# Rebuilding the head of a four-layer kernel: masks, constant rows, first splits and counts moved between engines

## The chip, the cores and the metric

The kernel runs on one core of a Trainium2 chip. The core has five engines with a queue of instructions each: PE (matrix multiply, into PSUM), DVE (vector), ACT (scalar functions and copies), POOL (elementwise work too) and SP, which here only issues transfers. They run side by side and wait for each other through semaphores. The metric is the time of one execution on the device in microseconds, the median over runs; a profiled execution gives a trace, whose span runs from the first to the last instruction.

## The reference

Four layers are applied to `x` of shape (8, 256, 256), each added to its input. Layers 0 and 1 are attention with 16 heads of 16 features, layer 2 a matrix chosen by category, layer 3 a small adapter with a layer norm. What the change touches lies in layers 0 and 1:

```python
# layer 0: queries from seq2 (f), keys and values from seq1 (x), and one key of each token for itself
query, key = seq2 + b_self, concat([seq1 + b_prev, seq2 + b_self], 1)
score_prev = einsum('bhqd,bhkd->bhqk', q, k[:, :, :l1]) * SCALE
mask = arange(l1)[None, :] < seq_len1[:, None]
score_prev = where(mask[:, None, None, :], score_prev, -inf)
score = concatenate([score_prev, score_self], -1); weights = softmax(score)
# layer 1: use_sparse by batch: attention over 32 listed keys per query, or dense with a bias
idx = prior_indices[:Ss]                  # (256, 32), with a mask of valid entries
sparse_out = softmax(where(index_mask, Q.Kg * scale, -inf)) . Vg
out = where(use_sparse, sparse_out, dense_out)
```

## The kernel before

The eight batches go through a software pipeline of turns (-1 to 9). A turn has a phase X, with the row maxima of layer 0 and the exponentials of layer 1, and a phase Y, with the maxima of layer 1 and the exponentials of layer 0. Phases overlap different batches: turn -1 holds only the first projections, turn 0 has no layer 1, turns 2 to 7 hold all parts. Turns 2 to 6 are one loop on every engine, the others are written out.

A phase is a list of 26 steps. Tables (lines 66 to 92) give for each piece of work the step at which it stands in the queue of its engine: FILLS for PE's products into the two work banks of PSUM, TAKES for their readers on ACT and DVE, MAX_STEPS and EXP_STEPS for the 16 heads' scores by rows (for the maxima) and by keys (for the exponentials), SUM_STEPS and COPY_STEPS for weights times values, SPLITS and STEP_OF for the rest. There is no time in them: they fix only the order on each engine, and semaphores do the rest. Three banks of PSUM take row scores, so PE runs at most three heads ahead of DVE's maxima.

To multiply f32 scores in bf16, q and k are split in three bf16 parts: ACT writes the high part (`split_hi`), `split_rest` (L356) subtracts it, ACT writes the middle part, `split_lo` (L362) the low one. In layer 0 POOL does split_rest and split_lo, in layer 1 DVE. SP then copies the parts into `q_stack` and `k_stack` with six, four and two transfers (L402), plus one of `mask_rows` (L414): PE's first scores (L542) wait for all 13. The stacks also have constant rows, which POOL fills at the start (L1184 to L1189).

Before the first turn: SP loads tokens, weights and small inputs. PE transposes f and x, multiplies the bias columns by the weights (`setup_first`, L509), then makes q and k (L492). DVE computes the head biases (`head_biases`), the masks of all eight batches on one partition (`key_masks`), the index list (`list_index`) and starts `count_listed` (L907, L909): 32 counts, each of two instructions, that find how often each key is listed for each query. The counts are needed in phase X of turn 1 (`countT`). Five stand before turn -1's phase Y, seven ahead of phase X of turn 0, one each at steps 0 to 19 of its phase Y. ACT waits for the head biases (`setup_taken`) before anything else, and its q and k copies (L755) add them. In phase Y of turn -1 and later turns DVE takes the self products (`l0_self_k`, `l0_self_qT`, L1026 to L1035); the maxima of layer 0 are `max_rows` (L940), and `split_max` prepares them for PE's transpose `l0_maxT` (L663), which ACT copies and sends to q_stack. PE's scores by keys (L554) wait for that.

## Time and profile before

| | us |
|---|---|
| median of 3 runs | 593.62 |
| lowest, highest | 590.34, 595.15 |
| the profiled execution's own time | 595.28 |
| its span | 593.5 |
| busy DVE, PE, ACT, POOL | 435.7, 490.2, 265.6, 206.7 |

The page gives busy time by engine over the whole span; the timeline lists the instructions in order of time, with the idle time of the engine ahead of each and what ended it. A row that merges several instructions (x14) gives the start of the first and the time to the end of the last. SPq and ACTq are transfers as they are issued; the mean granted TensorE clock of this execution is 0.928.

### The profile page before, as it was taken

How to read it: one execution, taken by the hardware profiler on the slowest of the kernel's cores; microseconds unless marked ns; L12 is line 12 of the kernel's file. 1: busy time of each engine (PE TensorE's matmuls, PEld its weight loads, DVE VectorE, ACT ScalarE, POOL GpSimd, SP SyncE). 2: the span in 40 equal slices, each digit the busy share in tenths (PEclk: the TensorE clock that was granted, in tenths of full speed). 3: DMA queues.
4: the chain of work that ended last, by engine and by line, in shares of the span. 5: the costliest groups of instructions: out<-in, count | busy, mean ns of one | idle time of the engine just before them, and what ended most of it. 6: DMA issues, size and time to landing. Idle time of an engine off the chain costs nothing. (4 is left out here: it accounts for less than half of the span.)

```text
span 593.5 us, 11027 instructions
## 1 busy us (share of the span) xinstructions
PE 490.2 (83%) x3342; PEld 323.0 (54%) x3342; DVE 435.7 (73%) x1166; ACT 265.6 (45%) x490; POOL 206.7 (35%) x168
## 2 busy tenths in 40 slices
PE   4729867979899989998999899998999897947774
PEld 4505445646466656665666566665666455525242
DVE  4999298587939893898489847885789777568732
ACT  1201803734574456546563647264826552611520
POOL 9800210133715381329232923274326502002002
PEclk9855978979999989999999999999999998989777
DMA  6220053033303160305231421133122300130200
GB/s 185 81 63 2 2 141 89 20 108 91 90 20 108 28 162 26 107 19 132 64 93 33 115 81 54 54 106 108 36 72 72 108 2 20 54 108 0 57 18 18
DMA packets 48720, 40.80 MB, mean 69 GB/s; under 512 B 9395, under 2 KB 48692, under 8 KB 48692
## 3 DMA queue, kind: packets, MB, share of 16 engines
q1 hardware_dynamic: 47876, 40.06, 24.5%
q10 hardware_dynamic: 816, 0.39, 0.2%
q8 instruction: 14, 0.23, 0.2%
q14 instruction: 14, 0.11, 0.1%
HBM read 12.72 MB, written 2.10 MB: 25 GB/s over the span
## 5 line engine op out<-in xcount | busy, mean ns | idle before, releaser
L790 ACT ACTIVATE weights<-ps_exp 128x512 f32<-128x512 f32 x256 | 142.6, 598 | 67.2 <-PE ps_exp L554 57.0
L947 DVE CUSTOM_DVE_ANT_0 ps_max<-ps_max,max_bias 128x256 f32<-128x256 f32 x256 | 101.4, 453 | 69.8 <-PE ps_max L542 69.6
L542 PE MATMUL ps_max<-k_stack,q_stack 97*128 97x256 bf16 x512 | 98.1, 291 | 24.0 <-DVE rowmax L940 10.6
L1201 POOL TENSOR_TENSOR weights<-weights,key_w 128x512 f32<-128x512 f32 x60 | 93.5, 1585 | 53.3 <-ACT weights L790 53.2
L554 PE MATMUL ps_exp<-q_stack,k_stack 100*128 100x256 bf16 x512 | 92.5, 277 | 7.4 <-DMA q_stack<-maxT 5.7
L574 PE MATMUL ps_sum<-weights,vals 128*32 128x256 f32 x1024 | 70.0, 392 | 19.2 <-DVE weights L978 12.3
L940 DVE TENSOR_REDUCE rowmax<-ps_max 128x2 f32<-128x512 f32 x128 | 80.4, 680 | 7.5 <-PE ps_max L542 7.5
L542 PEld LDWEIGHTS ps_max<-k_stack,q_stack 97*128 97x128 bf16 x512 | 45.7, 101 | 63.0 <-DVE rowmax L940 20.5
L554 PEld LDWEIGHTS ps_exp<-q_stack,k_stack 100*128 100x128 bf16 x512 | 48.2, 99 | 37.5 <-issue 9.0
L978 DVE TENSOR_TENSOR weights<-weights,key_w 128x512 f32<-128x512 f32 x68 | 64.2, 987 | 2.9 <-ACT weights L790 2.9
L552 PE MATMUL ps_exp<-unlistedT,gate_exp 128*128 128x512 bf16 x128 | 51.1, 399 | 13.0 <-issue 6.7
L574 PEld LDWEIGHTS ps_sum<-weights,vals 128*32 128x32 f32 x1024 | 27.8, 110 | 45.5 <-issue 9.7
L755 ACT ACTIVATE qk<-ps_work,b_heads 128x256 f32<-128x256 f32 x64 | 26.8, 472 | 38.7 <-PE ps_work L492 38.7
L356 POOL TENSOR_TENSOR rest<-qk,parts 128x1024 f32<-128x1024 f32 x8 | 17.1, 2132 | 75.9 <-ACT parts L731 75.9
L500 PE MATMUL ps_work<-w,fT 128*128 128x256 f32 x128 | 35.2, 423 | 4.7 <-DVE x L1048 3.3
L1232 POOL TENSOR_TENSOR self_wv<-self_v,self_w 128x128 f32<-128x128 f32 x32 | 12.8, 432 | 73.4 <-ACT self_w L818 73.4
L747 ACT ACTIVATE attnT<-ps_work 128x512 f32<-128x512 f32 x16 | 9.6, 597 | 61.8 <-PE ps_work L478 61.0
L947 DVE DVE_READ_ACCUMULATOR2_ANT rowmax<- 128x1 f32 x256 | 35.9, 140 | 0.0
L492 PE MATMUL ps_work<-attnT,w 128*128 128x256 f32 x128 | 33.5, 408 | 1.6 <-ACT attnT L747 0.9
L760 ACT ACTIVATE vals<-ps_work 128x512 f32<-128x512 f32 x16 | 9.6, 597 | 56.2 <-PE ps_work L500 56.2
L795 ACT ACTIVATE sums<-ps_sum 128x512 f32<-128x512 f32 x32 | 19.2, 599 | 29.3 <-PE ps_sum L574 29.3
L500 PEld LDWEIGHTS ps_work<-w,fT 128*128 128x128 f32 x128 | 25.2, 207 | 12.3 <-DVE x L1048 4.2
(138 smaller groups left out, 755.0 us busy)
## 6 DMA issues: line engine op xcount, KB each, us to landing
q_stack<-parts SPq DMA_DIRECT2D x96, 128.0 KB, 2.4
k_stack<-parts SPq DMA_DIRECT2D x96, 128.0 KB, 2.4
f_in<-in_fside_BxSxS SPq DMA_DIRECT2D x8, 256.0 KB, 4.2
x_in<-in_x SPq DMA_DIRECT2D x8, 256.0 KB, 4.4
wc<-in_L_cond_W SPq DMA_DIRECT2D x8, 256.0 KB, 2.7
out<-x SPq DMA_DIRECT2D x8, 256.0 KB, 2.2
w<-in_w_all SPq DMA_DIRECT2D x2, 512.0 KB, 5.2
w<-in_w_all SPq DMA_DIRECT2D x1, 1024.0 KB, 7.5
```

Of the source, the lines that this page charges most:

```text
L492: last = mm(dst[:, blk * S:(blk + 1) * S], w[:, c, blk * P:(blk + 1) * P], srcT[:, c, :], start=(c == 0), stop=(c == ND - 1))
L500: last = mm(dst[:, k * D:(k + 1) * D], srcT[:, c, k * P:(k + 1) * P], w[:, c, :], start=(c == 0), stop=(c == ND - 1))
L542: last = mm(dst[:, k * S:(k + 1) * S], q_stack[layer][0:ROWS_MAX, at, k * P:(k + 1) * P], k_stack[layer][0:ROWS_MAX, at, :], start=True, s ...
L552: mm(dst, gate_exp[:], unlistedT[:].rearrange("p t s -> p (t s)"), start=True, stop=False)
L554: last = mm(dst[:, k * S:(k + 1) * S], k_stack[layer][0:ROWS_EXP, at, k * P:(k + 1) * P], q_stack[layer][0:ROWS_EXP, at, :], start=not lay ...
L574: last = mm(ps_sum[j * STRIP:(j + 1) * STRIP, (g % 2) * S:(g % 2 + 1) * S], vals[layer][:, k, e, :], weights[:, e % RING, k * S:(k + 1) * ...
L755: last = op(qk[layer][:, which, cols_], bank(name)[:, cols_], ACT.Identity, bias=b_heads[:, layer, which, blk:blk + 1], scale=SCALE if whi ...
L790: op(weights[:, e % RING, :], ps_exp[:, e % 2, :], ACT.Exp).then_inc(exp_done, 1)
L940: v.tensor_reduce(rowmax[0][:, :, slot(e):slot(e) + 1], ps_max[:, e % MAX_BANKS, :].rearrange("p (t s) -> p t s", t=NT), AX.X, ALU.max).th ...
L947: last = v.tensor_tensor_reduce(scores, scores, max_bias[:, k, :], 1.0, MAX_START, ALU.add, ALU.max, rowmax[1][:, k, slot(e):slot(e) + 1])
L978: v.tensor_tensor(wt, wt, key_w[:], ALU.mult).then_inc(weighted_dve, 1)
L1201: g.tensor_tensor(wt, wt, key_w[:], ALU.mult).then_inc(weighted_pool, 1)
```

## The change

- Masks: `lens_i` and `lens` get one length per partition, eight partitions; one DVE instruction makes the masks of all batches (`masks`), and a new transfer on SP gathers them into `mask_rows` on one partition. SP waits for the masks ahead of the stacks, and in front of the first mask load for that transfer.
- Loads: the lens and column loads move ahead of the first weights on SP's queue.
- ACT: the wait for `setup_taken` moves from ACT's start to the q and k copies of turn -1.
- Constant rows: filled by DVE (`constant_rows`), two fills for layer 0 first of all, three for layer 1 after the low split.
- First splits: split_rest and split_lo of turn -1 move from POOL to DVE.
- Counts: two, two and two in DVE's head, around the splits; none ahead of phase X of turn 0; one at each of the 26 steps of its phase Y.
- The step tables of both phases are new.

```diff
--- before.py
+++ after.py
@@ -64,30 +64,30 @@
 STEPS = 26
-FILLS = {"X": {"l0_out": 0, "l1_q": 3, "countT": 19, "l1_k": 5, "priorT": 12, "l0_maxT": 17, "l0_self_v": 23,
-               "l0_v": 14},
...
-
-TAKES = {"X": {"l0_out": 0, "l1_q": 4, "l1_k": 5, "priorT": 12, "countT": 19, "l0_v": 17, "l0_maxT": 18,
-               "l0_self_v": 23},
...
-MAX_STEPS = {"X": (0, 1, 1, 1, 4, 4, 5, 6, 7, 8, 8, 8, 8, 11, 13, 13),
+FILLS = {"X": {"l0_out": 0, "priorT": 13, "countT": 19, "l1_k": 5, "l1_q": 4, "l0_maxT": 18, "l0_v": 14,
+               "l0_self_v": 24},
...
+TAKES = {"X": {"l0_out": 0, "l1_q": 4, "l1_k": 5, "priorT": 13, "countT": 19, "l0_v": 18, "l0_maxT": 20,
+               "l0_self_v": 24},
...
+MAX_STEPS = {"X": (0, 0, 1, 1, 4, 4, 5, 6, 6, 6, 7, 7, 8, 9, 10, 11),
              "Y": (2, 3, 4, 5, 6, 6, 7, 9, 10, 11, 12, 14, 15, 16, 18, 20)}
-EXP_STEPS = {"X": (0, 0, 1, 1, 2, 2, 3, 5, 5, 6, 6, 6, 7, 7, 8, 8),
-             "Y": (0, 0, 2, 2, 3, 3, 4, 4, 5, 5, 6, 6, 7, 7, 9, 9)}
-
-SUM_STEPS = {"X": (7, 11, 17, 18), "Y": (3, 5, 8, 10)}
-COPY_STEPS = {"X": (16, 23), "Y": (5, 11)}
+EXP_STEPS = {"X": (0, 0, 1, 2, 2, 2, 3, 5, 5, 6, 6, 7, 7, 7, 9, 10),
+             "Y": (0, 0, 2, 2, 3, 3, 4, 4, 5, 5, 6, 6, 7, 8, 9, 9)}
+
+SUM_STEPS = {"X": (8, 11, 17, 18), "Y": (3, 5, 8, 10)}
+COPY_STEPS = {"X": (18, 24), "Y": (5, 13)}
 SPLIT_MAX = {"X": 13, "Y": 20}
-SPLITS = {"X": (6, 7, 9, 13), "Y": (6, 6, 9, 12)}
-
-STEP_OF = {"dense_w": 8, "key_w": 9, "x_bo": 14, "max_bias": 21, "self_wv": 22, "self_w": 23, "layer_norm": 24,
+SPLITS = {"X": (6, 7, 8, 13), "Y": (6, 7, 9, 12)}
+
+STEP_OF = {"dense_w": 8, "key_w": 9, "x_bo": 11, "max_bias": 22, "self_wv": 22, "self_w": 25, "layer_norm": 24,
            "ln_end": 25}
 WEIGH_LAG = 3
@@ -136,6 +136,8 @@
...
+
+COUNTED_FIRST = 6
 def runs(part, t):
@@ -227,8 +229,8 @@
...
-        lens_i, lens = sb("lens_i", [1, B], I32), sb("lens", [1, B])
-        mask_rows = sb("mask_rows", [1, B, S], BF16)
+        lens_i, lens = sb("lens_i", [B, 1], I32), sb("lens", [B, 1])
+        masks, mask_rows = sb("masks", [B, S], BF16), sb("mask_rows", [1, B, S], BF16)
...
-        mask_f = weights[0:1, 0:B // NT, :].rearrange("p n s -> p (n s)").rearrange("p (b s) -> p b s", b=B)
...
+        mask_rows_loaded = sem("mask_rows_loaded")
...
@@ -384,15 +386,17 @@
                              w_all[first:first + n].rearrange("w (c p) n -> p w c n", p=P)).then_inc(loaded, 16)
             load_tokens(0)
+            sp.dma_start(lens_i[:], seq_len.rearrange("(n a) -> n a", a=1)).then_inc(lens_loaded, 16)
+            sp.dma_start(cols[:], b_cols).then_inc(cols_loaded, 16)
             load_weights(0, 2, w0_qk_loaded)
-            sp.dma_start(cols[:], b_cols).then_inc(cols_loaded, 16)
-            sp.dma_start(lens_i[:], seq_len.rearrange("(a n) -> a n", a=1)).then_inc(lens_loaded, 16)
             sp.dma_start(row[:], b_row).then_inc(row_loaded, 16)
...
             load_weights(2, 2, w0_vo_loaded)
             load_weights(4, 4, w1_loaded)
+            sp.wait_ge(masks_ready, 1)
+            sp.dma_start(mask_rows[:].rearrange("a b s -> a (b s)"), masks[:]).then_inc(mask_rows_loaded, 16)
...
@@ -416,7 +420,7 @@
             load_stacks(Turn(-1), 0, -1)
-            sp.wait_ge(masks_ready, 1)
+            sp.wait_ge(mask_rows_loaded, 16)
             sp.wait_ge(rows_set, 1)
             load_mask(0)
@@ -750,6 +754,8 @@
                     wait_filled(act, t, name)
                     wait(act, part_rest[layer], t.count(lambda i: i - back))
+                    if t.fixed and t.i == -1:
+                        act.wait_ge(setup_taken, 1)
...
-            act.wait_ge(setup_taken, 1)
             phase(Turn(-1), "Y")
             turns(act, turn)
@@ -855,15 +860,21 @@
                 dve.wait_ge(chain_sem, chain[0])
+            def constant_rows(layer):
+
+                v.memset(q_stack[layer][MASK_ROW:MASK_ROW + 1, :, :], 1.0)
+                v.memset(k_stack[layer][MASK_ROW:ROWS_EXP, :, :], -1.0).then_inc(rows_set, 1)
+                if layer:
+                    dve.wait_ge(rows_set, 2)
+                    v.memset(k_stack[1][MASK_ROW:MASK_ROW + 1, :, :], 0.0).then_inc(rows_set, 1)
+
             def key_masks():
                 dve.wait_ge(ident_ready, 1)
+                link(v.tensor_copy(iota_k[:], iota_i[:]))
                 dve.wait_ge(lens_loaded, 16)
-                v.tensor_copy(lens[:], lens_i[:])
-                link(v.tensor_copy(iota_k[:], iota_i[:]))
-                link(v.tensor_tensor(mask_f, iota_k[0:1, :].unsqueeze(1).to_broadcast([1, B, S]),
-                                     lens[:].unsqueeze(2).to_broadcast([1, B, S]), ALU.is_ge))
-                v.tensor_scalar(mask_rows[:], mask_f, MASKED, None, ALU.mult).then_inc(masks_ready, 1)
+                link(v.tensor_copy(lens[:], lens_i[:]))
+                v.tensor_scalar(masks[:], iota_k[0:B, :], lens[:, 0:1], MASKED, ALU.is_ge, ALU.mult).then_inc(masks_ready, 1)
             def head_biases():
...
-                if ph == "X" and t.fixed and t.i == 0:
-                    count_listed(5, 7)
...
@@ -1145,7 +1154,7 @@
...
                     if ph == "Y" and t.fixed and t.i == 0:
-                        count_listed(12 + s, 1)
+                        count_listed(COUNTED_FIRST + s, 1)
...
+            first = Turn(-1)
+            constant_rows(0)
+            key_masks()
             head_biases()
-            key_masks()
             list_index()
-            count_listed(0, 5)
-            phase(Turn(-1), "Y")
+            count_listed(0, 2)
+            split_rest(dve, v, first, 0, -1)
+            count_listed(2, 2)
+            split_lo(dve, v, first, 0, -1)
+            constant_rows(1)
+            count_listed(4, COUNTED_FIRST - 4)
+            phase(first, "Y")
             output_biases()
             turns(dve, turn)
@@ -1181,14 +1197,6 @@
             for layer in range(2):
-                g.memset(q_stack[layer][MASK_ROW:MASK_ROW + 1, :, :], 1.0)
-                g.memset(k_stack[layer][MASK_ROW:ROWS_EXP, :, :], -1.0).then_inc(rows_set, 1)
-                if layer == 0:
-                    pool.wait_ge(rows_set, 1)
-            pool.wait_ge(rows_set, 2)
-            g.memset(k_stack[1][MASK_ROW:MASK_ROW + 1, :, :], 0.0).then_inc(rows_set, 1)
-            pool.wait_ge(rows_set, 3)
-            for layer in range(2):
...
             def phase_y(t):
-                if t.runs("l0_proj"):
+                if t.runs("l0_proj") and not (t.fixed and t.i == -1):
                     split_rest(pool, g, t, 0, -1)
                     split_lo(pool, g, t, 0, -1)
...
-            phase_y(Turn(-1))
             turns(pool, turn)
```

## Rows read from the trace of the kernel before

**Rows 1.** The page, part 1: busy us (share of the span), instructions, by engine.
```profile
PE 490.2 (83%) x3342; PEld 323.0 (54%) x3342; DVE 435.7 (73%) x1166; ACT 265.6 (45%) x490; POOL 206.7 (35%) x168
```

**Rows 2.** The chain of waits that ended last, its earliest piece: start us, us, what.
```profile
583.45 0.04 issue
```

**Rows 3.** Timeline, first 60 us: start, us, engine, line, work, count [idle before <-releaser].
```profile
2.37 3.51 POOL L1184 MEMSET q_stack<- 1x4096 bf16 x1
...
7.28 3.57 PE L509 MATMUL ps_exp<-cols,w 128*128 128x1 f32 x16 [1.49 <-DMA cols<-in_b_cols]
...
12.95 0.60 ACT L747 ACTIVATE fT<-ps_work 128x512 f32<-128x512 f32 x1 [6.65 <-DVE b_heads L877]
...
13.60 3.78 PE L492 MATMUL ps_work<-fT,w 128*128 128x256 f32 x8 [2.75 <-ACT fT L747]
...
17.18 3.13 PE L492 MATMUL ps_work<-xT,w 128*128 128x256 f32 x8
...
19.00 2.18 DVE L866 TENSOR_SCALAR mask_rows<-weights 1x2048 bf16<-1x2048 f32 x1
...
21.27 1.06 ACT L731 ACTIVATE parts<-qk 128x1024 bf16<-128x1024 f32 x1
...
22.35 1.99 SPq L402 DMA_DIRECT2D q_stack<-parts  x3
...
22.84 2.50 DVE L907 TENSOR_SCALAR sums<-iota_k,idx_f 128x256 f32<-128x256 f32 x2
...
30.27 0.63 SPq L414 DMA_DIRECT2D k_stack<-mask_rows  x1
30.78 0.42 DVE L882 COPY b_selfrow<-ps_exp 128x256 f32<-128x256 f32 x1
...
32.22 1.46 PE L542 MATMUL ps_max<-k_stack,q_stack 97*128 97x256 bf16 x6 [6.38 <-DMA k_stack<-mask_rows]
...
33.80 7.15 DVE L909 SCALAR_TENSOR_TENSOR sums<-iota_k,idx_f,sums 128x256 f32<-128x256 f32 x14
...
40.87 9.65 DVE L940 TENSOR_REDUCE rowmax<-ps_max 128x2 f32<-128x512 f32 x16
```

**Rows 4.** Timeline, 74 to 107 us: phase Y of turn 0 and phase X of turn 1.
```profile
74.41 0.17 DVE L998 TENSOR_TENSOR denom<-ps_work,self_w 128x16 f32<-128x16 f32 x1 [11.40 <-PE ps_work L582]
...
77.92 0.42 DVE L1009 TENSOR_TENSOR attn<-attn,recip 128x256 f32<-128x256 f32 x1
...
78.26 5.46 DVE L909 SCALAR_TENSOR_TENSOR sums<-iota_k,idx_f,sums 128x256 f32<-128x256 f32 x12
...
84.08 0.69 DVE L1026 TENSOR_TENSOR self_k<-ps_work,b_selfrow 128x512 f32<-128x512 f32 x1 [0.36 <-PE ps_work L500]
...
86.66 0.68 DVE L940 TENSOR_REDUCE rowmax<-ps_max 128x2 f32<-128x512 f32 x1
...
106.17 0.61 PE L554 MATMUL ps_exp<-q_stack,k_stack 100*128 100x256 bf16 x4 [0.93 <-DMA q_stack<-maxT]
```

**Rows 5.** DVE's instructions by shape, whole span: busy us, mean ns of one | idle before.
```profile
L356 DVE TENSOR_TENSOR rest<-qk,parts 128x1024 f32<-128x1024 f32 x8 | 10.4, 1300 | 9.3 <-ACT parts L731 9.3
L362 DVE TENSOR_TENSOR parts<-rest,parts 128x1024 bf16<-128x1024 f32 x8 | 9.7, 1217 | 0.0
...
L1032 DVE TENSOR_TENSOR self_qk<-ps_work,self_k 128x512 f32<-128x512 f32 x8 | 5.5, 692 | 0.8
...
L1098 DVE TENSOR_SCALAR max_bias<-unlisted,sparse 128x512 f32<-128x512 f32 x8 | 3.8, 479 | 0.0
```

**Rows 6.** Timeline of phase X of a steady turn, 266 to 290 us.
```profile
268.55 1.29 DVE L940 TENSOR_REDUCE rowmax<-ps_max 128x2 f32<-128x512 f32 x2 [1.29 <-PE ps_max L542]
...
275.26 1.33 DVE L356 TENSOR_TENSOR rest<-qk,parts 128x1024 f32<-128x1024 f32 x1 [0.39 <-ACT parts L731]
...
284.49 0.28 PE L663 MATMUL ps_work<-ident_b,max_parts 128*128 128x128 bf16 x2 [0.33 <-DVE max_parts L970]
...
288.44 0.61 PE L554 MATMUL ps_exp<-q_stack,k_stack 100*128 100x256 bf16 x4 [0.74 <-DMA q_stack<-maxT]
```

12 rows, old and new, of tables (FILLS, TAKES) are left out of this document.

## The prediction, made before the result was known

> **What bounds the kernel now.** I read the page first: in the busy shares [rows 1] PE has 83% and DVE 73%, so no engine is full over the whole span and the answer lies in stages. The chain of waits [rows 2] reaches back only to 583.45 us of 593.5, into the tail; it says nothing of the head that the change rebuilds. So I went to the timeline of the first 60 us [rows 3], then to that of 50 to 107 us [rows 4], where the work moved out of the head must land.
>
> Two chains run side by side in the head. The first is bias, projection, split, stacks: PE's small bias products start at 7.28 when the columns land; DVE scales the bias; only then, at 12.95, may ACT copy the fT tile, because its first act is a wait for that bias; the q and k products end at 20.31, the high split at 22.33, and SP then issues 13 transfers without a gap until 30.90. PE's first scores come at 32.22 [rows 3]. The second is DVE's own list: biases, masks, the index list, five counts, the self scores, then seven counts (14 instructions, 33.80 to 40.95), then the first maximum at 40.87 [rows 3]. The scores had been ready 8 us earlier. **The end of the head is set by DVE**, and what is to be asked of each edit is what it does to DVE's list up to that first maximum.
>
> **The change, part by part.**
>
> *Copies free of the bias wait.* ACT takes fT and xT when PE has them, so PE runs its 16 bias products and then q with no gap. The weights' transfer is queued 0.85 us later (behind the lens and column transfers), bounded by 7.28, the start of the bias products now, and 8.1; I take 7.6. Then 7.6 + 3.57 (bias) + 6.71 (q and k, 13.60 to 20.31) = 17.9, and + 2.02 (k copy and high split, 20.31 to 22.33) = 19.9, against 22.33 [rows 3]. SP's 13 issues take 8.55 us (22.35 to 30.90), and PE starts 1.32 later: first scores at 29.8, 2.4 us earlier. The bias wait now stands in front of the q copy, with the k copy and the high split behind it; it is met near 12, three microseconds before q, and costs nothing. If it were late, all of SP's issues would be.
>
> *First splits on DVE instead of POOL.* POOL's two splits make room for nothing on SP's queue: the issues follow each other from 22.35 to 30.90 whatever the splits do [rows 3]. On DVE they cost 1.30 and 1.22 us [rows 5].
>
> *Masks over eight partitions.* The last mask instruction, 2.18 us [rows 3], and the one ahead of it become one over 256 elements; a 512-element one of this kind takes 0.48 [rows 5]. The rows then need one transfer through SP, about 0.6 us of issue. SP waits there for the masks, with the 13 stack issues queued behind it; masks near 10.5 against 19.9 make it free. If that cover were gone, PE's first scores would slip by as much.
>
> *Constant rows on DVE.* Five fills leave POOL, where one of 4096 elements took 3.51 us [rows 3]; nothing on the path waited there. On DVE no fill is in the trace. It is bounded by 1.03 ns an element, (1217 - 692) ns over 512 elements [rows 5], so 4.3 us, and by half of it, 2.2 us, as for one-source work in SBUF (0.48 us for 512 elements) [rows 5]. I take 4.3: the nearest row is the same fill on POOL, whose 0.86 ns an element is closer to 1.03 than to half of it [rows 3]. The Trainium skill (VectorE: DVE Perf Modes, section Zero memsets can be issued as uint32) states that a memset takes one cycle per element whatever the type; by it and its clock of 0.96 GHz the estimate is also 4.3 us, and the faster case of 2.2 falls away. No run so far shows it.
>
> The first two fills run from about 0.75 to 9.4, in DVE's idle time before 7.28 and a little past it. The other three stand *behind the low split*, and they are on the path.
>
> *DVE's list, summed.* 9.4 + 1.1 (masks) = 10.5; biases follow the bias products at 11.2 and end near 12.2; index list 1.66 (the stretch from 21.18 to 22.84) [rows 3] to 13.9; two counts 1.8 to 15.7. DVE then waits for the high split until 19.9, and everything behind waits with it: these 4.2 us stay empty. Then 1.3 (rest, 21.2), two counts 1.8 (23.0; ACT's middle split of 1.06 is done by then), low split 1.22 (24.2), three fills 13.0 (37.2), two counts 1.8 (39.0), self scores 3.0 (30.78 to 33.80 [rows 3]). With some 0.05 us between dependent instructions: **first maximum at 42.2 against 40.87, +1.3.** The seven counts (7.15) and the mask work leave this list, the three fills (13.0) and the splits (2.5) come in.
>
> *One count per step.* Before, 12 counts stood ahead of the first maximum of turn 0 and 20 in phase Y; now 6 and 26. Before the first unfold of Y, DVE idles 11.40 us [rows 4], and one more count fits there free; between the two unfolds there is one fewer (-0.9). But after the second unfold, at 78.34, there were six counts (5.46, 0.91 each) ahead of the self scores and now there are eleven (10.0), and one more (0.91) between self scores and the next first maximum. PE's self product covered the six: DVE waited only 0.36 for it [rows 4]. So: second unfold ends at 78.34 + 1.3 - 0.9 = 78.7; self scores start at 88.7 (84.08 before) and take 2.6 (84.08 to 86.66); with the last count the first maximum of turn 1 is at about 92.2 against 86.66 [rows 4]. **+5.5, the 1.3 included.** In turn 1 the x1T sum now stands behind the second maximum and the split of rest behind the twelfth; counted through, the maxima's split ends 16.2 us after the first maximum (15.4 now), so +0.7 more. The score keys of 106.17 [rows 4], which wait for the transfer of the maxima, come at about 112.4: **+6.2**.
>
> *The steps of all later turns.* Phase Y keeps DVE's and ACT's order. In phase X of the six turns that run all parts, two DVE waits go or shrink: 1.29 us (the fifth maximum waits for PE's product in front of it) and 0.39 [rows 6]; at best -1.7 a turn, -10 in all. Against that, maxima seven to twelve come to depend on PE's k product and on ACT's exponentials (about 1.5 us of new waits), and PE's transposition of the maxima, at 284.49, now stands behind the last value sum, which costs up to 1.1 at the keys of 288.44 [rows 6]; +6.6 in all. All maxima, the six weighings and the split of rest stay ahead of the split of maxima, so DVE's sum there is unchanged. I take 0.
>
> **Sum.** 595.28 + 6.2 = 601.5 for the profiled execution's own time (span 593.5 and 1.8 around it). It lies 1.7 above the median of 593.62, so against the medians: **599.8 us**.
>
> **The rivals.**
> - *The fills are quick (other side).* At 2.2 us each the three take 6.5, the first maximum comes at 35.7 and the sum is 599.8 - 6.5 = 593.3, no change. The edge is one number: at about 2.2 us a fill the change pays for itself, below that it gains; with no fill cost at all PE's scores at 29.8 bind, the first maximum is near 30.4 and the time 588. For it: DVE does one-source work at two elements a nanosecond; against: POOL's fill row.
> - *The steps pay.* If the 1.29 and 0.39 us waits go in six turns and nothing replaces them: 599.8 - 10 = 589.8. For it: DVE sets phase X; against: the same sum of DVE work up to the split of maxima, and the new place of l0_maxT.
> - *The steps cost.* The late transposition of the maxima at 1.1 us in six turns: 599.8 + 6.6 = 606.4. For it: the keys at 288.44 wait for exactly that transfer [rows 6]; against: the last value sum may come early enough.
>
> **How the numbers follow.** Forecast, slow fills with the later turns near nothing: 0.5, with its own range 597 to 604. Quick fills 0.15 (588 to 594), steps pay 0.15 (588 to 592), steps cost 0.2 (604 to 608). A measurement here tells about 1% from no change, that is 587.7 and 599.6. Half of the forecast's range nearly touches 599.6: I give slower 0.50 (0.3 of the forecast, all of "steps cost"), same 0.38, faster 0.12 (the low ends of the two gaining cases). The range 590 to 607 leaves out the ends of both sides.
>
> **What would show it.** Right: DVE rows of MEMSET near 4.3 us, three of them between 24 and 38 us; PE's scores near 30 and the first maximum of turn 0 near 42; DVE without idle time from the second unfold of turn 0 to the first maximum of turn 1, near 92; turns as long as before. Wrong: MEMSET rows near 2.2 or below; a first maximum near 32 to 36; a DVE that waits for PE's self product although eleven counts stand ahead of it; turns shorter or longer by more than 0.5 us, which would put the cause in the steps and not in the head.

## The result, and the profile after

The median falls from 593.6 to 589.53 us; the ratio of the runs is 0.9945, with an interval of [0.9923, 0.9966]. That is 0.55% faster, where 1% slower was forecast (599.8); it lies within 1%, which had a chance of 0.38, and half a microsecond below the range of 590 to 607. The profiled execution has 590.36 us with a span of 588.6, against 595.28 and 593.5: 4.9 us less.

| Moment | before | forecast | after |
|---|---|---|---|
| high split ends | 22.33 | 19.9 | 18.28 |
| first row scores of turn 0 (PE) | 32.22 | 29.8 | 28.17 |
| first maximum of turn 0 (DVE) | 40.87 | 42.2 | 38.04 |
| second unfold of turn 0 ends | 78.34 | 78.7 | 73.58 |
| first maximum of turn 1 | 86.66 | 92.2 | 86.73 |
| score keys of phase Y, turn 1 | 106.17 | 112.4 | 107.55 |
| end of span | 593.5 | 599.7 | 588.6 |

Two things stand in this table. At the score keys of turn 1 the kernel is 1.4 us *late*, as the forecast said in sign but not in size (6.2). Between there and the end it wins 6.3 us, where the forecast had nothing.

Part 1 of the page (busy us and share of the span, instructions), which answers to [rows 1]:

```profile
PE 479.5 (81%) x3320; PEld 320.0 (54%) x3342; DVE 437.4 (74%) x1172; ACT 266.8 (45%) x490; POOL 185.7 (32%) x161
```

PE is busy 10.7 us less [rows 1]; its matrix products are the same, though 22 of their records are missing here (x3320 against x3342 weight loads). DVE is busy 1.7 us more, with the splits and fills that it took over.

The timeline of the head after (start, us, engine, line, work, count, and in brackets the idle time before and what ended it), which answers to [rows 3]:

```profile
1.66 3.47 DVE L865 MEMSET q_stack<- 1x4096 bf16 x1 [1.66 <-PEq L1306]
...
5.94 3.47 DVE L866 MEMSET k_stack<- 4x4096 bf16 x1 [0.80 <-issue]
...
6.92 3.55 PE L513 MATMUL ps_exp<-cols,w 128*128 128x1 f32 x16 [1.37 <-DMA w<-in_w_all]
...
9.95 0.34 DVE L877 TENSOR_SCALAR masks<-iota_k,lens 8x256 bf16<-8x256 f32 x1
...
10.33 3.76 PE L496 MATMUL ps_work<-fT,w 128*128 128x256 f32 x8
...
13.88 2.37 PE L496 MATMUL ps_work<-xT,w 128*128 128x256 f32 x8
...
17.22 1.06 ACT L735 ACTIVATE parts<-qk 128x1024 bf16<-128x1024 f32 x1
...
21.15 1.22 DVE L364 TENSOR_TENSOR parts<-rest,parts 128x1024 bf16<-128x1024 f32 x1
...
23.28 3.47 DVE L865 MEMSET q_stack<- 1x4096 bf16 x1 [0.91 <-issue]
...
27.55 3.47 DVE L866 MEMSET k_stack<- 4x4096 bf16 x1 [0.80 <-issue]
...
28.17 1.46 PE L546 MATMUL ps_max<-k_stack,q_stack 97*128 97x256 bf16 x6 [6.39 <-DMA k_stack<-mask_rows]
31.51 1.76 DVE L869 MEMSET k_stack<- 1x2048 uint32 x1 [0.48 <-DVE k_stack L866]
...
38.04 9.65 DVE L951 TENSOR_REDUCE rowmax<-ps_max 128x2 f32<-128x512 f32 x16
...
50.49 1.99 PE L504 MATMUL ps_work<-w,fT 128*128 128x256 f32 x8 [0.83 <-ACT maxT L777]
```

DVE still sets the end of the head: PE has scores at 28.17, and the first maximum comes 9.9 us later without a wait. From the end of the low split (21.15 + 1.22 = 22.37) to the end of the third fill (33.27) DVE spends 10.9 us on the constant rows of layer 1. The third fill, of zeros, appears with half the elements in a type twice as wide, and takes half the time.

Phase Y of turn 0 and the start of turn 1, after (same columns), which answers to [rows 4]:

```profile
70.63 0.17 DVE L1009 TENSOR_TENSOR denom<-ps_work,self_w 128x16 f32<-128x16 f32 x1 [9.28 <-PE ps_work L586]
...
73.49 10.04 DVE L920 SCALAR_TENSOR_TENSOR sums<-iota_k,idx_f,sums 128x256 f32<-128x256 f32 x22
...
83.45 0.69 DVE L1037 TENSOR_TENSOR self_k<-ps_work,b_selfrow 128x512 f32<-128x512 f32 x1
...
86.73 1.28 DVE L951 TENSOR_REDUCE rowmax<-ps_max 128x2 f32<-128x512 f32 x2
...
107.55 0.61 PE L558 MATMUL ps_exp<-q_stack,k_stack 100*128 100x256 bf16 x4 [1.12 <-DMA q_stack<-maxT]
```

The first unfold comes 3.8 us earlier than at 74.41, but then 22 count instructions (eleven counts) hold DVE for 10 us. The self keys at 83.45 wait for nothing. Where 4.76 us were won at the second unfold (73.58 against 78.34), all of it is gone at the first maximum of turn 1.

Phase X of a steady turn after (same columns), which answers to [rows 6]:

```profile
270.17 3.21 DVE L951 TENSOR_REDUCE rowmax<-ps_max 128x2 f32<-128x512 f32 x5 [1.27 <-PE ps_max L546]
...
280.63 1.04 POOL L1231 TENSOR_TENSOR x_bo<-xT,b_o 128x512 f32<-128x512 f32 x1
...
280.76 0.97 DVE L973 TENSOR_TENSOR self_gap<-self_score,max 128x32 f32<-128x32 f32 x1
...
282.54 0.29 PE L667 MATMUL ps_work<-ident_b,max_parts 128*128 128x128 bf16 x2 [0.74 <-DVE max_parts L981]
...
286.54 0.61 PE L558 MATMUL ps_exp<-q_stack,k_stack 100*128 100x256 bf16 x4 [1.17 <-DMA q_stack<-maxT]
```

The wait of 1.29 us for PE's scores is still there (1.27), in front of a later maximum; the one of 0.39 ahead of the split of rest [rows 6] is gone. PE's transposition of the maxima waits for DVE's split of them (0.74), not for the value sum in front of it. That split has become longer, 2.2 us instead of 1.2: its second instruction, `self_gap`, now runs beside POOL's addition `x_bo` (280.63 to 281.67) and takes 0.97 us, where it took 0.19 in the kernel before (at 283.48, the addition over at 283.40). It is so in each of these turns.

What did change is the length of the steady turns. The stretches below begin and end where DVE starts the weights of the keys in phase Y of turns 3 to 6, rounded. Columns: stretch, length, busy us of each engine with its instructions, then the granted clock of TensorE, the share of DMA and GB/s. First before, then after:

```profile
182.00:244.00 62.00, 56.72 (x412) 38.32 (x410) 47.11 (x133) 32.89 (x61) 26.83 (x22) 0.97 0.29 77
244.00:304.70 60.70, 55.37 (x416) 37.77 (x412) 47.22 (x133) 32.89 (x61) 27.00 (x22) 1.00 0.30 79
304.70:367.00 62.30, 57.08 (x418) 38.67 (x415) 47.43 (x133) 32.90 (x62) 27.16 (x22) 0.97 0.27 77
367.00:427.50 60.50, 55.25 (x413) 37.65 (x411) 47.13 (x133) 32.89 (x61) 26.88 (x22) 1.00 0.28 79
```

```profile
182.00:242.00 60.00, 54.53 (x409) 37.78 (x410) 46.88 (x133) 32.83 (x61) 27.23 (x21) 1.00 0.30 80
242.00:302.40 60.40, 54.84 (x413) 37.98 (x412) 47.18 (x133) 32.88 (x62) 27.49 (x21) 1.00 0.29 79
302.40:363.00 60.60, 55.13 (x421) 37.98 (x412) 47.47 (x133) 33.17 (x62) 27.48 (x21) 1.00 0.28 79
363.00:423.40 60.40, 54.93 (x414) 37.99 (x412) 47.27 (x133) 32.98 (x62) 27.46 (x21) 1.00 0.28 79
```

Before, turns of 62.0 and 62.3 us take turns with 60.7 and 60.5, and the granted clock is 0.97 in the long ones alone. After, all four are 60.0 to 60.6 at 1.00. DVE's busy time is the same in both (47.2 us a turn), but not its parts: over these four turns its weighings by key fall from 28.0 to 23.5 us, and the split of rest, the maximum with the self score and `self_gap` together rise from 7.0 to 12.3.

### The profile page after: what moved, and what is told of

It is laid out like the page before. It is cut to its first block and busy times, and to the rows that moved or that the text cites. A ratio compares the mean times of both kernels' runs of the same rounds, so it can differ in the third digit from the quotient of the medians.

```text
span 588.6 us, 11006 instructions
## 1 busy us (share of the span) xinstructions
PE 479.5 (81%) x3320; PEld 320.0 (54%) x3342; DVE 437.4 (74%) x1172; ACT 266.8 (45%) x490; POOL 185.7 (32%) x161
## 5 line engine op out<-in xcount | busy, mean ns | idle before, releaser
L1209 POOL TENSOR_TENSOR weights<-weights,key_w 128x512 f32<-128x512 f32 x60 | 96.3, 1631 | 49.1 <-ACT weights L796 48.7
L951 DVE TENSOR_REDUCE rowmax<-ps_max 128x2 f32<-128x512 f32 x128 | 82.0, 684 | 9.7 <-PE ps_max L546 9.2
L578 PE MATMUL ps_sum<-weights,vals 128*32 128x256 f32 x1024 | 67.7, 385 | 8.9 <-ACT weights L796 6.2
L989 DVE TENSOR_TENSOR weights<-weights,key_w 128x512 f32<-128x512 f32 x68 | 56.6, 864 | 2.4 <-ACT weights L796 2.4
L556 PE MATMUL ps_exp<-unlistedT,gate_exp 128*128 128x512 bf16 x106 | 41.8, 395 | 6.8 <-ACT weights L796 5.3
L496 PE MATMUL ps_work<-attnT,w 128*128 128x256 f32 x128 | 36.2, 433 | 5.5 <-DVE self_qk L1043 4.5
L504 PE MATMUL ps_work<-w,fT 128*128 128x256 f32 x128 | 33.5, 407 | 8.1 <-ACT maxT L777 4.0
L358 POOL TENSOR_TENSOR rest<-qk,parts 128x1024 f32<-128x1024 f32 x7 | 14.9, 2135 | 79.0 <-ACT parts L735 79.0
L751 ACT ACTIVATE attnT<-ps_work 128x512 f32<-128x512 f32 x16 | 9.6, 598 | 62.3 <-PE ps_work L482 61.4
L496 PEld LDWEIGHTS ps_work<-attnT,w 128*128 128x128 f32 x128 | 26.1, 214 | 11.5 <-DVE self_qk L1043 4.8
```

The lines of the kernel that those rows point to most:

```text
L496: last = mm(dst[:, blk * S:(blk + 1) * S], w[:, c, blk * P:(blk + 1) * P], srcT[:, c, :], start=(c == 0), stop=(c == ND - 1))
L504: last = mm(dst[:, k * D:(k + 1) * D], srcT[:, c, k * P:(k + 1) * P], w[:, c, :], start=(c == 0), stop=(c == ND - 1))
L556: mm(dst, gate_exp[:], unlistedT[:].rearrange("p t s -> p (t s)"), start=True, stop=False)
L578: last = mm(ps_sum[j * STRIP:(j + 1) * STRIP, (g % 2) * S:(g % 2 + 1) * S], vals[layer][:, k, e, :], weights[:, e % RING, k * S:(k + 1) * ...
L951: v.tensor_reduce(rowmax[0][:, :, slot(e):slot(e) + 1], ps_max[:, e % MAX_BANKS, :].rearrange("p (t s) -> p t s", t=NT), AX.X, ALU.max).th ...
L989: v.tensor_tensor(wt, wt, key_w[:], ALU.mult).then_inc(weighted_dve, 1)
```

## The experiments

Each is measured against the kernel before on the same chip; the ratio and its 95% interval are given.

### Which half: the head or the step tables (E1, E2)

E1 is the kernel after with the six step tables, SPLITS and STEP_OF of before. E2 is the kernel before with those of after. The core of E1's diff (E2's is the same, turned round):

```diff
-SUM_STEPS = {"X": (8, 11, 17, 18), "Y": (3, 5, 8, 10)}
-COPY_STEPS = {"X": (18, 24), "Y": (5, 13)}
+SUM_STEPS = {"X": (7, 11, 17, 18), "Y": (3, 5, 8, 10)}
+COPY_STEPS = {"X": (16, 23), "Y": (5, 11)}
...
```

> The changed kernel with its new head and its one count per step, but with the step tables of the kernel before. Theory 1 (two halves: the head loses in turn 0's phase Y what it gained, the later gain is the steps'): the first maximum stays near 38 us, the first key weights of turn 1 come about 1 us later than before (121.4), nothing is won after that: 594 to 595.5 us, no faster than before. Theory 2 (the whole gain is the head's, the drift in later turns is an accident of phase): about 589.5 us, like the changed kernel.

> The kernel before with the new step tables alone; head, counts and masks as before. Theory 1 (the steps win about 0.9 us a turn in phase X): 586.5 to 588.5 us, faster than the changed kernel by one or two us. Theory 2 (the whole gain is the head's): 593.6 us, as before.

| Kernel | ratio | span of the profiled run | mean granted clock, all runs |
|---|---|---|---|
| before (same chip) | 1 | 593.5 | 0.933 |
| E1, new head | 1.0106 [1.0036, 1.0175] | 597.5 | 0.925 |
| E2, new tables | 0.992 [0.9885, 0.9955] | 584.7 | 0.944 |
| after | 0.9945 [0.9923, 0.9966] | 588.6 | 0.938 |

The two halves have opposite signs: the head alone loses, by more than the 594 to 595.5 us that were expected of it, and the tables alone win. In the spans of these single executions they add up: +4.0 and -8.8 make -4.8, against -4.9 measured. In the ratios they do so less well: 1.0106 times 0.992 is 1.0025, where 0.9945 was measured, and E1's interval alone is 0.7% wide to either side. So the signs are shown, and a sum without a remainder is not. In E1 the split of the maxima starts 2.0 us earlier in turn 0 than before, 2.9 us later in turn 1, and 3.1 to 3.3 later in every turn after that: a debt made once, by the counts, and carried to the end. In E2 the same landmark is level in turn 0 and then gains in nearly every turn, down to -8.6 and -8.5 in the last two. So the gain of the change is made in the turns, by the order on the queues.

The last column bears on the size. Among the 18 runs of the kernel before beside E1 and E2, a run is 3.2 us shorter for each 0.01 that its mean granted clock is higher (a straight line through them). By that line E2's higher clock would be 3.5 of the 5.3 us between the means of its runs and of those of before, and E1's lower clock 2.7 of its 5.7. That is an estimate from a spread between runs, and says nothing of what moves the clock.

### The head: fills and counts (E3, E4, E8)

E3 takes the three fills behind the low split from DVE and gives them to POOL (the waits of POOL ahead of them are left out):

```diff
-            constant_rows(1)
...
+            pool.wait_ge(counted, 1)
+            g.memset(q_stack[1][MASK_ROW:MASK_ROW + 1, :, :], 1.0)
+            g.memset(k_stack[1][MASK_ROW:ROWS_EXP, :, :], -1.0).then_inc(rows_set, 1)
+            pool.wait_ge(rows_set, 2)
+            g.memset(k_stack[1][MASK_ROW:MASK_ROW + 1, :, :], 0.0).then_inc(rows_set, 1)
```

> The changed kernel with the three constant-row fills of layer 1 given back to POOL, begun after the first count. If these fills are on the path that sets the first maximum: DVE's list loses the stretch from 23.28 to 33.31 (10.0 us), PE's scores of 28.17 become the limit, the first maximum of turn 0 falls from 38.04 to about 29, and the time by about 9 us to 580.5. Rival (the first maximum does not set the end, something in phase Y of turn 0 takes it back): under 3 us of gain, 586.5 or more.

582.42 us, ratio 0.9866 [0.9811, 0.9921]; span 579.5, so 9.1 less than after. The timeline of E3's head:

```profile
13.18 3.51 POOL L1206 MEMSET q_stack<- 1x4096 bf16 x1 [9.28 <-DVE sums L918]
...
20.19 3.51 POOL L1209 MEMSET k_stack<- 1x4096 bf16 x1
...
29.73 9.66 DVE L951 TENSOR_REDUCE rowmax<-ps_max 128x2 f32<-128x512 f32 x16 [1.72 <-PE ps_max L546]
```

The first maximum comes at 29.73 against 38.04, and now DVE waits 1.72 us for PE. Nothing waits for POOL. In the medians E3 is 7.1 us below the kernel after. The fills cost the changed kernel 8.3 us at the end of the head: 10.9, less the 1.7 that DVE then waits for PE and 0.9 by which this run's low split ended later (23.29 against 22.37). On POOL each takes 3.51 us and costs nothing in this place, behind the first instructions of the counts. In the kernel before the same fills did hold DVE up: the last scaling of the bias (L877, one input, 128x2) started at 11.15 beside the fill of 9.38 to 12.89 and took 1.77 us, to 12.92; after, with no fill beside it, it takes 0.17. ACT's copy of fT [rows 3] waited for it.

E4 leaves the fills on DVE and pulls the counts forward, two at each of the first 13 steps of turn 0's phase Y instead of one at each of 26:

```diff
-                    if ph == "Y" and t.fixed and t.i == 0:
-                        count_listed(COUNTED_FIRST + s, 1)
+                    if ph == "Y" and t.fixed and t.i == 0 and s < 13:
+                        count_listed(COUNTED_FIRST + 2 * s, 2)
```

> The changed kernel with two counts at each of the first 13 steps of turn 0's phase Y in place of one at each of 26. Theory (the counts behind the second unfold are on the path, 4.8 us of it): the first unfold comes about 2 us later than 70.6, because 26 counts of 0.92 take 24 us, no count is left behind it, and the first maximum of turn 1 comes near 83.4 against 86.7: 586 to 587 us. Rival (PE's self product and the transfers hide the late counts, or the delayed unfold eats the gain): 589 to 590 us.

591.68 us, ratio 1.0001 [0.9962, 1.004]: no gain, and above both expected ranges. Its timeline:

```profile
48.78 27.89 DVE L920 SCALAR_TENSOR_TENSOR sums<-iota_k,idx_f,sums 128x256 f32<-128x256 f32 x52
...
65.08 2.13 POOL L358 TENSOR_TENSOR rest<-qk,parts 128x1024 f32<-128x1024 f32 x1 [10.25 <-ACT parts L735]
...
68.37 2.12 POOL L364 TENSOR_TENSOR parts<-rest,parts 128x1024 bf16<-128x1024 f32 x1 [1.17 <-ACT parts L739]
...
76.59 0.17 DVE L1009 TENSOR_TENSOR denom<-ps_work,self_w 128x16 f32<-128x16 f32 x1
...
85.16 0.69 DVE L1037 TENSOR_TENSOR self_k<-ps_work,b_selfrow 128x512 f32<-128x512 f32 x1 [5.74 <-PE ps_work L504]
...
87.77 1.27 DVE L951 TENSOR_REDUCE rowmax<-ps_max 128x2 f32<-128x512 f32 x2
```

The same kernel's count instructions from 60 to 77 us (number, then minimum/median/maximum in ns, first and last start):

```profile
L920 DVE SCALAR_TENSOR_TENSOR sums<-iota_k,idx_f,sums x29: 473/485/2372, 59.6 to 76.2; 128x256 f32<-128x256 f32 x29
```

All 26 counts now run in one block of 27.89 us, and it outlasts the 9.28 us for which DVE waited ahead of the first unfold: that comes at 76.59 instead of 70.63. What was saved behind the unfolds is lost ahead of them. The self keys wait 5.74 us for PE, which was waiting for the unfolds, and the first maximum of turn 1 is at 87.77 against 86.73.

The block is longer than its count for a reason of its own. An instruction of a count takes 0.47 to 0.49 us, but two take 2.37 and 2.34: those that meet POOL's two splits, at 65.08 for 2.13 us and at 68.37 for 2.12. Each ends some 0.2 us behind POOL's instruction. That is some 1.9 us each, 3.8 of the 27.89; in the kernel after the block (12.23 us, 49.12 to 61.35) is over before POOL's split begins, at 65.65. The Trainium skill (SBUF — State Buffer, section Who interferes with whom) has it as a rule: a DVE instruction with two SBUF inputs and a GpSimd instruction that reads SBUF share a read port, and the second waits until the first is done. E4 agrees, at 2.37 us for 0.48. So does E3 for the other half of the rule, that a GpSimd instruction which only writes does not hold up such a DVE instruction: its four count instructions from 20.36 run beside a fill of POOL and take 1.79 us, as without it.

E8 joins what the two showed. The fills stay on POOL as in E3. The counts are dealt out so that each gap gets no more than it holds and POOL's splits meet none: eleven in the head (six, two and three where two, two and two were), two at each of steps 0 to 8, three behind the unfolds. Its diff against E3:

```diff
-                        count_listed(COUNTED_FIRST + s, 1)
+                        if s < 9:
+                            count_listed(11 + 2 * s, 2)
+                        elif 14 <= s < 17:
+                            count_listed(29 + s - 14, 1)
...
-            count_listed(0, 2)
+            count_listed(0, 6)
...
-            count_listed(2, 2)
+            count_listed(6, 2)
...
-            count_listed(4, COUNTED_FIRST - 4)
+            count_listed(8, 3)
```

> The changed kernel with layer 1's constant rows filled by POOL, and the 32 counts put where DVE idles: six ahead of the first split, two between the splits, three behind, two at each of the first nine steps of turn 0's phase Y and three behind the second unfold. If the late counts are on the path: with fills alone on POOL 582.4 us; here DVE reaches the second unfold 0.9 us earlier, PE's self product (5.7 us behind it) sets the self scores instead of eleven counts, and the first maximum of turn 1 comes 5 to 6 us earlier than with the fills alone: 576 to 578 us. Rival (turn 1 takes it back, as it waits for the transfers of the stacks): 581 to 583.

576.68 us, ratio 0.9729 [0.9671, 0.9788], as expected. Its timeline:

```profile
29.78 9.66 DVE L951 TENSOR_REDUCE rowmax<-ps_max 128x2 f32<-128x512 f32 x16 [1.94 <-PE ps_max L546]
...
40.62 16.81 DVE L920 SCALAR_TENSOR_TENSOR sums<-iota_k,idx_f,sums 128x256 f32<-128x256 f32 x36
...
62.26 0.17 DVE L1009 TENSOR_TENSOR denom<-ps_work,self_w 128x16 f32<-128x16 f32 x1 [4.82 <-PE ps_work L586]
...
69.91 0.69 DVE L1037 TENSOR_TENSOR self_k<-ps_work,b_selfrow 128x512 f32<-128x512 f32 x1 [2.65 <-PE ps_work L504]
...
72.62 1.28 DVE L951 TENSOR_REDUCE rowmax<-ps_max 128x2 f32<-128x512 f32 x2
```

The 36 instructions of eighteen counts (16.81 us) fit ahead of the first unfold, where DVE still waits 4.82 us. Six instructions stand behind the unfolds, and the self keys wait 2.65 us for PE. The first maximum of turn 1 comes at 72.62 against 86.73 after. E8 beats both kernels: with the fills and the counts in these places, the new head is worth some 2% more than the old one under the same tables (0.9729 against E2's 0.992).

### The steady turn: is it DVE's waits and weighings? (E5, E6, E7)

In the new tables two pairs of DVE's weighings by key no longer stand together (heads 2 and 3, and 6 and 7, counted from 0), and the 68 weighings take 56.6 us instead of 64.2. Three runs ask whether this, or the place of the product for q, is the gain. E5 puts the weighing of head 3 back beside that of head 2 in the kernel after. E6 parts these two in the kernel before. E7 moves, in the kernel before, only the fill of layer 1's q product by one step:

```diff
E5
-EXP_STEPS = {"X": (0, 0, 1, 2, 2, 2, 3, 5, 5, 6, 6, 7, 7, 7, 9, 10),
+EXP_STEPS = {"X": (0, 0, 1, 1, 2, 2, 3, 5, 5, 6, 6, 7, 7, 7, 9, 10),
E6
-EXP_STEPS = {"X": (0, 0, 1, 1, 2, 2, 3, 5, 5, 6, 6, 6, 7, 7, 8, 8),
+EXP_STEPS = {"X": (0, 0, 1, 2, 2, 2, 3, 5, 5, 6, 6, 6, 7, 7, 8, 8),
E7
-FILLS = {"X": {"l0_out": 0, "l1_q": 3, "countT": 19, "l1_k": 5, "priorT": 12, "l0_maxT": 17, "l0_self_v": 23,
+FILLS = {"X": {"l0_out": 0, "l1_q": 4, "countT": 19, "l1_k": 5, "priorT": 12, "l0_maxT": 17, "l0_self_v": 23,
```

> The changed kernel with the fourth exponential of phase X named one step earlier: PE and ACT keep their order, and on DVE alone the weighing of head 3 moves next to that of head 2, ahead of the seventh maximum, as in the kernel before. Theory A (the steps win because DVE's weighings, which slow down beside POOL's, no longer stand in pairs): weighings of heads 2 and 3 go from 0.68 and 0.95 us to some 1.6 each, DVE's sum over 68 weighings from 56.6 towards 62 us, and the time rises by about 1 us a turn in six turns, to 594 to 596 us. Theory B (the steps win because DVE no longer waits for PE's product in front of the fifth maximum): no change, 589 to 590 us.

> The kernel before with the opposite edit alone: the fourth exponential is named one step later, so that the weighing of head 3 follows the seventh maximum. Theory A (pairs of weighings): DVE's 68 weighings fall from 64.2 to about 59 us and the time by 4 to 6 us, to 587 to 589. Theory B: no change from 591.6 to 593.6.

> The kernel before with l1_q filled one step later, behind the fifth and sixth maxima's scores, and nothing else. Theory B (the wait of 1.29 us at the fifth maximum is what the steps won): that wait goes, the time falls by about 1 us a turn in six turns, to 586 to 588. Theory A: the wait moves to the maxima behind the k product, the q and k copies come 0.8 us later, no gain, 592 to 595.

E5 0.9942 [0.9912, 0.9972], the same as after; E6 1.0005 [0.9973, 1.0037] and E7 1.0033 [0.9999, 1.0066], no gain over before. DVE's instructions by shape (busy us, mean ns of one, idle before), in the kernel before and then in E7:

```profile
L940 DVE TENSOR_REDUCE rowmax<-ps_max 128x2 f32<-128x512 f32 x128 | 80.4, 680 | 7.5 <-PE ps_max L542 7.5
L978 DVE TENSOR_TENSOR weights<-weights,key_w 128x512 f32<-128x512 f32 x68 | 64.2, 987 | 2.9 <-ACT weights L790 2.9
```

```profile
L940 DVE TENSOR_REDUCE rowmax<-ps_max 128x2 f32<-128x512 f32 x128 | 81.1, 680 | 14.4 <-PE ps_max L542 14.4
L978 DVE TENSOR_TENSOR weights<-weights,key_w 128x512 f32<-128x512 f32 x68 | 56.2, 871 | 2.6 <-ACT weights L790 2.5
```

E7 has the short weighings, 56.2 us, and none of the gain: DVE's wait for PE's scores rises from 7.5 to 14.4 us in return. E5, with 55.1, and E6, with 60.9, show no link between these sums and the time either; E5's pair did not get longer by standing together (1.29 us for both). So none of these edits alone makes or undoes the gain. Parting heads 6 and 7 was not tried by itself.

### The steady turn: PE's wait at the value sums, and the clock (E9 to E12)

In the kernel before the second value sum of each phase X waits for DVE's weighing of head 7. The line of the timeline, and three of the stretches of 1 us around it (length, busy us, granted clock behind POOL's column):

```profile
217.69 1.94 PE L574 MATMUL ps_sum<-weights,vals 128*32 128x256 f32 x16 [1.58 <-DVE weights L978]
```

```profile
216.00:217.00 1.00, 0.10 (x1) 0.00 (x0) 1.00 (x3) 0.75 (x1) 1.00 (x2) 1.00 0.42 107
217.00:218.00 1.00, 0.31 (x4) 0.23 (x8) 1.00 (x2) 0.00 (x0) 1.00 (x1) 0.82 0.66 179
218.00:219.00 1.00, 1.00 (x16) 0.45 (x8) 1.00 (x1) 0.00 (x0) 1.00 (x2) 0.50 0.79 222
```

PE does little from 216 to 217.7, and then the granted clock is 0.50, which is 1.2 GHz, for some 3.4 us. It is so at 217.69 and 340.46 us, in every second turn; the same wait in the turns between brings no fall. In the kernel after no stretch between 144 and 470 us has one. The theory was that a shorter wait keeps the clock. E9 moves that one sum behind two more steps in the kernel before; E10 gives the kernel before the three tables that pace maxima, exponentials and sums in phase X; E11 moves the sum ahead in the kernel after; E12 gives the kernel before (with its old head) all the new tables but those three.

```diff
E9
-SUM_STEPS = {"X": (7, 11, 17, 18), "Y": (3, 5, 8, 10)}
+SUM_STEPS = {"X": (7, 13, 17, 18), "Y": (3, 5, 8, 10)}
E10
-MAX_STEPS = {"X": (0, 1, 1, 1, 4, 4, 5, 6, 7, 8, 8, 8, 8, 11, 13, 13),
+MAX_STEPS = {"X": (0, 0, 1, 1, 4, 4, 5, 6, 6, 6, 7, 7, 8, 9, 10, 11),
...
E11
-SUM_STEPS = {"X": (8, 11, 17, 18), "Y": (3, 5, 8, 10)}
+SUM_STEPS = {"X": (8, 8, 17, 18), "Y": (3, 5, 8, 10)}
```

> The kernel before with one edit: in phase X the second value sum stands behind the scores of the last two maxima instead of ahead of them. Theory C (the steps win because PE no longer stands idle for 1.6 us at the second value sum, which waits for DVE's weighing of head 7; behind that idle stretch the granted clock falls from 2.4 to 1.2 GHz in every second steady turn and the turn gets 1.6 us longer): part of the idle stretch goes, fewer falls of the clock between 144 and 500 us than the three of the kernel before, turns of 60.6 us without the long ones: 588 to 590 us. If the idle stretch stays because the last scores wait for DVE as well: the same falls and 591.5 to 593.6. Theory of DVE's own time: no change.

> The kernel before with three of the new tables of phase X alone, those that pace the scores: maxima, exponentials and value sums; head, counts, fills of the banks, copies, splits and phase Y as before. Theory C: PE's wait at the second value sum goes, the granted clock stays at 2.4 GHz between 144 and 500 us, every steady turn takes 60.5 us, and the time falls by 4 to 5 us, to 586.5 to 588.5, as with all new tables. Rival (the gain needs the other tables: the splits named earlier, the transposition of the maxima, phase Y): 591 to 593.

> The changed kernel with the second value sum put back ahead of the last three maxima, right behind the first sum. Theory C: PE stands at it until DVE has weighed head 7, an idle stretch of 1.5 us or more in each steady turn; the clock falls again in some steady turns, and turns of 61 to 62 us appear: 593 to 597 us. Rival (the idle stretch costs nothing, DVE sets the phase): 589 to 590.

> The kernel before with all new step tables except the three that pace the scores of phase X (maxima, exponentials, value sums): the complement of the run with the new pace alone. If the gain of the tables lies in the splits named earlier, the later fills and phase Y: 586.5 to 588.5 us. If it needs both halves together: no more than 1 us of gain, 591 to 594, and PE's wait of 1.6 us at the second value sum stays, with falls of the granted clock in some steady turns.

| Kernel | ratio | wait of the sums for DVE, 144 to 470 us | steady turns, us | clock falls, 144 to 470 us |
|---|---|---|---|---|
| before | 1 | 9.3 | 62.1 and 60.6 in turn | 2 |
| E9 | 0.9972 [0.9944, 1.0001] | 2.1 | 60.7 | none |
| E10 | 1.0014 [0.9978, 1.005] | 2.2 | 61.0, and 62.1 with a fall | 2, at another place |
| E11 | 1.0248 [1.0192, 1.0303] | 9.9 | 62.2 | none |
| E12 | 1.0023 [0.9995, 1.005] | 9.3 | 61.4 | none |
| after | 0.9945 [0.9923, 0.9966] | 0.3 at most | 60.4 to 60.6 | none |

PE's products of the value sums between 144 and 470 us (busy us, mean ns | idle before, by releaser), in the kernel before, in E9, in E11 and in the kernel after:

```profile
L574 PE MATMUL ps_sum<-weights,vals 128*32 128x256 f32 x704 | 48.8, 396 | 13.0 <-DVE weights L978 9.3 <-ACT weights L790 3.7
```

```profile
L574 PE MATMUL ps_sum<-weights,vals 128*32 128x256 f32 x708 | 47.5, 385 | 5.8 <-ACT weights L790 3.7 <-DVE weights L978 2.1
```

```profile
L578 PE MATMUL ps_sum<-weights,vals 128*32 128x256 f32 x672 | 44.4, 385 | 14.4 <-DVE weights L989 9.9 <-ACT weights L796 3.7 <-issue 0.8
```

```profile
L578 PE MATMUL ps_sum<-weights,vals 128*32 128x256 f32 x704 | 46.5, 385 | 4.0 <-ACT weights L796 3.7
```

E9 does in the profiled run what the theory asks: the wait goes from 9.3 to 2.1 us, the falls are gone, each product is 385 ns instead of 396, and each turn takes 60.7 us, as the turns without a fall do before. In the times its interval just touches 1, so it is not established as a gain. E11 contradicts the theory: with 9.9 us of waits for DVE and no fall, its turns are the longest. There the wait costs time by itself: its sums wait 14.4 us where those of after wait 4.0, 10.4 more over the 5.2 turns of 62.2 us in this stretch, so 2.0 a turn, and its turns are 1.75 us longer. E12 keeps the whole wait of 9.3 us and has no falls either. E10 shortens the wait at the sums, but in it PE's transposition of the maxima waits 1.7 us for DVE in every turn, and the clock falls behind two of these waits, at 163.3 and 286.2 us. So a wait at the sums does not decide by itself whether the clock falls, and neither half of the tables wins alone.

All fourteen traces together say more, between 144 and 470 us. E1, E6 and E7, which have the old tables or all but one step of them, show three falls each; E2, E3, E4, E5 and E8, which have all the new ones or all but one step, show none, with the old head or the new. Each of the 13 falls (two before and two in E10 besides) stands behind a wait of PE for DVE of 1.4 to 1.7 us, while many such waits, and all those of E11 and E12, bring no fall. So in these traces the wait goes ahead of every fall without being enough for one. What remains shown: with the falls a turn of before takes 62.1 us and without them 60.7, 1.5 us each or 0.75 a turn on average; after averages 60.5 against 61.4, so falls make up most of the 0.9 us in these profiled runs. Why the clock falls in one turn and not in the next, and what else in the two halves of the tables must come together for the gain, stays open.

## Why the prediction was wrong

**The sign failed on one step: "The steps of all later turns ... I take 0."** From the score keys of turn 1 to the end the run wins 6.3 us (from +1.4 to -4.9), and E2 shows that the tables do it (0.992 by themselves). The prediction counted DVE's waits and work in phase X. Its sum came out: DVE is busy 47.2 us a turn in both, and the 1.29 us wait came back as 1.27 behind another instruction, as "new waits" had it. That was partly luck, as the shorter weighings and the longer split of the maxima, of which it had neither, cancel each other. What it left out was PE: it gave PE's own pace in a steady turn no term, though in the kernel before every second turn has a stretch at a granted clock of 0.50 and is 1.5 us longer. In the profiled runs that covers most of the 0.9 us a turn in four turns. The turn ahead of them, from 120.89 to 180.81 before and from 122.27 to 180.74 after, is 1.45 us shorter, and there too the clock is at 0.50 from 125.5 to 132.3 us in the kernel before alone. Together the turns with a fall make some 4.4 of the 6.3 us. That the tables remove these stretches by their shorter waits is not shown (E11, E12). The prediction's own sign of a cause in the steps, turns shorter by more than 0.5 us, did appear. No row of the prediction shows the granted clock; the stretches of turns would have, at 0.97 and 1.00. The lower bound of its range for this step, -10 us, did hold the 6.3.

**The head was sized at +6.2 where +1.4 was measured.** DVE as the engine that ends the head was right, and that PE's earlier scores (2.4 us forecast, 4.1 measured) would be hidden. Three terms were too large, the first by its price and the other two in part by luck:
- *Fills.* "I take 4.3" for each, 13.0 for three. Measured 10.9, with the idle time ahead of the first: 3.47 + 3.47 + 1.76 us of rows and 0.91 + 0.80 + 0.48 us ahead of them. A fill of 4096 elements takes 0.85 ns an element, as on POOL [rows 3], and the zero fill took half of it, which the sum had not allowed for. The Trainium skill (VectorE: DVE Perf Modes, section Zero memsets can be issued as uint32) says that a zero fill of 2-byte elements can be issued with half the elements; the trace shows that, as 1x2048 uint32 in 1.76 us. Its one cycle an element, at its clock of 0.96 GHz, makes an estimate of 4.27 us for each of the other two; the rows read 3.47, and the measurement decides. That the first two fills end at 9.4 as forecast is luck: they are shorter, but start at 1.66 instead of 0.75 and have 0.80 us between them.
- *The high split.* "19.9" came at 18.28. The bias products started at 6.92 instead of 7.6, and the products for k took 2.37 us instead of the 3.13 [rows 3] that the sum had copied from before: PE ran them with no gap behind the bias products, where it had idled 2.75 us ahead of q before [rows 3]. The missing gap is not what made it quicker: E3, with the same order and no gap either, has 3.13, and E2, with the head of before and a gap of 2.89, has 2.32. With the new head these products vary from 1.89 (E4) to 3.13, and the start of the bias products from 6.92 to 7.42 (E1), so this part is chance between executions.
- *The self values.* The second product of layer 0's self values, 3.69 us in the kernel before, took 1.99 after (at 50.49). No term had it; 0.96 us of the miss arise between the first maximum and the unfold, where it stands. It is not a gain of the change: E2, E9 and E12, with the head of before, have 1.99 as well. In the profiled execution of the kernel before the granted clock was 0.50 until 57 us, in E2 until 52, after until 48.

Together these bring the second unfold 5.1 us ahead of the forecast (73.58 against 78.7).

**Counts: right.** Eleven counts behind the second unfold were to cost 5.2 us net (0.4 late at the unfold, 5.5 at the first maximum). Measured: from 4.76 early to 0.07 late, 4.83. E8 shows how much of it was avoidable. The +0.7 from there to the score keys was 1.3, and came by another way: the split of the maxima ends 15.5 us behind the first maximum in both kernels, not at 16.2, but PE's transposition starts 0.9 us behind the split, when its value product ends (99.95 to 103.35), where before it started 0.15 behind it.

**The rivals.** *The fills are quick* was wrong in price (3.47 for two of the three, 1.76 for the zeros, not 2.2) but it named the number on which the sign of the head hangs; E3 shows the head with no fill behind the splits at 29.73, against "near 30.4". *The steps pay*, at 589.8, came nearest in time and for another reason than its own: of its two waits only the 0.39 went, and the split of rest behind it grew from 1.33 to 1.65 us. *The steps cost* fell for the steady turns: the transposition waits for DVE at 282.54, and the keys come 4.0 us behind it (286.54) as before (288.44 - 284.49). It was near in another place: the split of the maxima, 1.0 us longer beside POOL, is a price that the new steps do pay in each of these turns; what they would win without it was not tried. The splits on DVE (1.22 each), the masks (one of 0.34 us), the copies without the bias wait (fT at 4.73) and SP's free queue came as described. Two readings of the kernel before were incomplete. Of POOL's fills it says that nothing on the path waited there; the bias did, as shown under E3. And POOL's two splits had cost DVE something: two count instructions of the head that met them took 2.22 and 2.34 us, where they take 0.35 and 0.48 alone, 3.7 us that the move of the splits saved against the 2.4 it cost.

## What to carry to other kernels

A term of zero for a reordered steady loop needs the granted clock of single turns beside the engines' sums: turns of two lengths with the same work in them are a sign that something other than work sets the length. The sums are worth reading by instruction too, as parts that grow and shrink can cancel. Work moved to the engine that ends a stage is paid in full even where each piece is small; put it on an engine that has nothing queued behind it, at a time when no instruction beside it is held up (here POOL, behind the first counts: 1.3% below before instead of 0.55%). Filler work needs a gap that is known to hold it, at the price that it has beside what other engines do in that gap (0.48 or 2.37 us here).

## What the runs showed of the hardware that was not expected

- In the kernel before the granted clock fell to 1.2 GHz for some 3.4 us in every second steady turn, behind about 1.6 us in which PE waited, and the turn was 1.5 us longer. All 13 falls between 144 and 470 us in the fourteen traces stand behind such a wait of 1.4 to 1.7 us; the same waits in the turns between, in E11 and in E12 brought no fall.
- An instruction of a count on DVE that met a split of POOL took 2.37 us instead of 0.48 (E4), and `self_gap`, beside POOL's addition `x_bo`, 0.97 instead of 0.19 in each steady turn after.
- A DVE instruction on 128x2 elements with one input took 1.77 us beside a fill of POOL, to 0.03 us behind the fill's end, and 0.17 without one.
- The two fills of 4096 elements on DVE had 0.91 and 0.80 us without a row ahead of them; behind the second fill of the run DVE went on 0.03 us later (5.94 + 3.47 to 9.44).
- The bf16 zero fill of 4096 elements appears on DVE as 2048 of uint32 (1.76 us) and on POOL as 4096 of bf16 (3.51 us, E3).
